# Another order of the relative and the plain attention groups within a round

### What does this kernel compute?

```python
# _L0_attn_ref: the "plain" attention
scores = jnp.einsum('bhqd,bhkd->bhqk', q, k) / np.sqrt(HEAD_DIM)
attn = jax.nn.softmax(scores, axis=-1)
out = jnp.einsum('bhqk,bhkd->bhqd', attn, v)
return residual + (out @ w_out + b_out)
...
# _L0_ffn_ref: the "relative" attention, then the experts
ac = jnp.einsum('bihd,bjhd->bhij', q, k)
bd_full = jnp.einsum('bihd,phd->bhip', q, p)
bd = bd_full[:, :, jnp.arange(Ss)[:, None], rel]
att = jax.nn.softmax((ac + bd) * scale, axis=-1)
src = src + attn_out
x2 = _layernorm(src, ln2_g, ln2_b)
sel = jax.nn.sigmoid(x2 @ sel_w)
scores, idx = jax.lax.top_k(sel, K)
...
return src + moe_out
```

### What does the change do?

The kinds of the eight groups of a round are 0, 0, 1, 0, 0, 1, 1, 1 instead of 0, 0, 1, 0, 1, 0, 1, 1, with the heads in step. The last relative group is the fifth of the round and no longer the sixth, so all steps that are counted from it stand 16 slots earlier. Every group does the same work as before. The tables become as long as the whole run, with no other effect.

```diff
-KIND = (0, 0, 1, 0, 1, 0, 1, 1)
-HEADS_OF = (0, 1, 0, 2, 1, 3, 2, 3)
+TOKENS = 4096
+ROUNDS = TOKENS // T
+KIND = (0, 0, 1, 0, 0, 1, 1, 1) * ROUNDS
+HEADS_OF = (0, 1, 0, 2, 3, 1, 2, 3) * ROUNDS
 GROUPS = 2 * NG
 NPROB = 12
-LAST_REL, LAST_PLAIN = 5, 7
+LAST_REL, LAST_PLAIN = (4,) * ROUNDS, 7
...
-        r = b + 16 * LAST_REL
+        r = b + 16 * LAST_REL[it]
         put(r + 25, "onT", it, 0)
         put(r + 27, "out", it, 0)
...
-            if KIND[g % GROUPS] == 0:
+            if KIND[g] == 0:
                 put(16 * g - 25 + 4 * h, "rot", g, h)
                 put(16 * g - 23 + 4 * h, "rot_split", g, h)
...
         def rel(g):
-            return KIND[g % GROUPS] == 0
+            return KIND[g] == 0
...
-            return g // GROUPS * NG + HEADS_OF[g % GROUPS]
+            return g // GROUPS * NG + HEADS_OF[g]
```

More of the change, by code:

```diff
@@ L34 @@
 (S1, K1), (S2, K2) = [(-float(z.real), float(z.imag) ** 2) for z in np.roots(ERF_A[::-1]) if z.imag > 0]
-KIND = (0, 0, 1, 0, 1, 0, 1, 1)
-HEADS_OF = (0, 1, 0, 2, 1, 3, 2, 3)
+TOKENS = 4096
+ROUNDS = TOKENS // T
+KIND = (0, 0, 1, 0, 0, 1, 1, 1) * ROUNDS
+HEADS_OF = (0, 1, 0, 2, 3, 1, 2, 3) * ROUNDS
 GROUPS = 2 * NG
 NPROB = 12
-LAST_REL, LAST_PLAIN = 5, 7
+LAST_REL, LAST_PLAIN = (4,) * ROUNDS, 7
 PV = (10, 10, 18, 18)
-TOKENS = 4096
 CAP = TOKENS + P
@@ L415, in rel @@
         def rel(g):
-            return KIND[g % GROUPS] == 0
+            return KIND[g] == 0
         def rel_count(g):
-            return g // GROUPS * NG + HEADS_OF[g % GROUPS]
+            return g // GROUPS * NG + HEADS_OF[g]
         def u_of(g):
-            return HEADS_OF[g % GROUPS] % 2
+            return HEADS_OF[g] % 2
         LAP = [0, 4 * P, 7 * P, 9 * P, 10 * P]
@@ L474, in _ @@
                 sp.dma_start(x_in[:, :, :], io["x"][it].rearrange("(t p) c -> p t c", p=P)).then_inc(x_loaded, 16)
-            sp.wait_ge(ring2_free, RING2["prob", GROUPS * (rounds - 1) + LAST_REL, 15] + 1)
+            sp.wait_ge(ring2_free, RING2["prob", GROUPS * (rounds - 1) + LAST_REL[-1], 15] + 1)
             sp.dma_start(keys[:, :].rearrange("d (e s) -> d e s", e=E0), io["keys"].rearrange("e d s -> d e s"))\
@@ L960, in _ @@
                     pair_turn(step)
-                    pe.wait_ge(pair_free, PAIR["proj", g // GROUPS, KIND[g % GROUPS]] + 1)
-                    gl, a = HEADS_OF[g % GROUPS], KIND[g % GROUPS]
+                    pe.wait_ge(pair_free, PAIR["proj", g // GROUPS, KIND[g]] + 1)
+                    gl, a = HEADS_OF[g], KIND[g]
                     pe.matmul(pair[:, 0, :], strip[:, gl, 0:4, :], q_hi[:, a, :], start=True, stop=False)
@@ L973, in _ @@
                         pe.wait_ge(wpu_ready, 1)
-                    head = HEADS_OF[g % GROUPS] * HG + n
+                    head = HEADS_OF[g] * HG + n
                     q = qrep[0:96, g % 3, :]
@@ L1023, in _ @@
                     if n == 0:
-                        pe.wait_ge(misc_free, MISC["v", g // GROUPS, KIND[g % GROUPS]] + 1)
+                        pe.wait_ge(misc_free, MISC["v", g // GROUPS, KIND[g]] + 1)
                         if g:
@@ L1028, in _ @@
                         ins = pe.matmul(acc[32 * h:32 * h + HD + 1, :],
-                                        vext[:, KIND[g % GROUPS], n, HG * HEADS_OF[g % GROUPS] + h, :],
+                                        vext[:, KIND[g], n, HG * HEADS_OF[g] + h, :],
                                         probs[:, (g * 16 + HG * n + h) % NPROB, :], start=n == 0, stop=n == TT - 1)
@@ L1442, in _ @@
                     after(dve.reciprocal(rden[:, :, :], o[:, :, :, HD]))
-                    gl = HEADS_OF[g % GROUPS]
-                    dst = on_tm[:, KIND[g % GROUPS], :, 32 * gl:32 * gl + 32].rearrange("p t (h d) -> p t h d", h=HG)
+                    gl = HEADS_OF[g]
+                    dst = on_tm[:, KIND[g], :, 32 * gl:32 * gl + 32].rearrange("p t (h d) -> p t h d", h=HG)
                     dve.tensor_tensor(dst, o[:, :, :, 0:HD],
```

### Where does the old version spend its time?

How to read it: one execution, slowest core, us unless ns; L and a number is a source line. 1 busy time by engine, 2 the same in 40 slices (tenths; PEclk the granted TensorE clock), 3 DMA queues, 4 the chain that set the end, 5 groups by cost and what they waited for, 6 DMA issues and landing times.

```text
span 2283.4 us, 29080 instructions
## 1 busy us (share of the span) xinstructions
PE 1868.7 (82%) x9502; PEld 1236.0 (54%) x9502; DVE 1336.1 (59%) x2792; ACT 1126.2 (49%) x1956; POOL 1016.5 (45%) x1122
## 2 busy tenths in 40 slices
PE   5999999999999989999999999899925924535474
PEld 2765566566556656655665666576515922323243
DVE  5566756766685666567566756756512434646543
ACT  1455555555555555555554555555512416656621
POOL 4332444335254433534452444435132468888324
PEclk9999999999999999999999999999967967767787
DMA  1000000000000000000000000000216732222123
GB/s 45 1 1 5 1 13 8 5 5 12 9 1 10 10 5 3 13 10 1 8 12 6 3 10 8 1 6 12 76 46 197 210 67 36 34 36 35 19 73 105
DMA packets 104047, 66.11 MB, mean 29 GB/s; under 512 B 11405, under 2 KB 98202, under 8 KB 103898
## 3 DMA queue, kind: packets, MB, share of 16 engines
q1 hardware_dynamic: 71866, 39.11, 6.2%
q0 software_dynamic: 24832, 21.58, 4.8%
q10 hardware_dynamic: 7200, 3.54, 0.6%
HBM read 35.67 MB, written 28.53 MB: 28 GB/s over the span
## 4 chain that ended last, share of the span: by engine, by line
PE 59%; DVE 14%; POOL 13%; issue 6%; SPq 4%; ACT 2%; DMA 2%; POOLq 1%; ACTq 0%; DVEq 0%
PE ring L988 10%; PE acc L1028 9%; POOL acc_all L677 9%; PE ring L1011 7%; PE ring L1016 5%; PE ring L1015 5%; PE ring L1017 5%; DVE negmax L1436 4%; PE ring L991 3%; DVE rot_a L1427 2%; DVE rot_b L1428 2%; PE misc L926 2%; SPq L508 1%; POOL xs L690 1%; PE misc L933 1%
## 5 line engine op out<-in xcount | busy, mean ns | idle before, releaser
L1436 DVE TENSOR_REDUCE negmax<-ring 128x1 f32<-128x512 f32 x1024 | 694.2, 688 | 442.1 <-PE ring L988 253.4
L744 ACT ACTIVATE probs<-ring 128x512 f32<-128x512 f32 x1024 | 603.9, 597 | 605.7 <-PE ring L1017 406.3
L988 PE MATMUL ring<-kmask,qrep 96*128 96x512 f32 x1024 | 454.5, 444 | 73.4 <-DVE negmax L1436 71.6
L1011 PE MATMUL ring<-qrep,kmask 128*128 128x512 f32 x1024 | 414.3, 405 | 9.8 <-ACT probs L744 9.4
L988 PEld LDWEIGHTS ring<-kmask,qrep 96*128 96x128 f32 x1024 | 192.8, 188 | 284.4 <-DVE negmax L1436 153.0
L626 POOL TENSOR_TENSOR rot_a<-rot_a,rot_b 128x512 f32<-128x512 f32 x128 | 163.3, 1276 | 212.6 <-DVE rot_b L1428 212.2
L1028 PE MATMUL acc<-probs,vext 128*9 128x512 f32 x2048 | 249.5, 605 | 0.1
L581 POOL TENSOR_TENSOR pool_spare<-neghalf 128x1 f32<-128x1 f32 x64 | 12.3, 193 | 515.4 <-ACT krep L737 513.1
L677 POOL DMA_INDIRECT acc_all<-ys,slots x128 | 215.3, 1682 | 45.7 <-issue 37.4
L1011 PEld LDWEIGHTS ring<-qrep,kmask 128*128 128x128 f32 x1024 | 194.6, 190 | 65.1 <-ACT qrep L753 14.6
L631 POOL TENSOR_TENSOR u_lo<-rot_a,u_hi 128x512 fp32r<-128x512 f32 x128 | 165.5, 1293 | 98.0 <-ACT u_hi L749 98.0
(11 more groups left out here) (302 smaller groups left out, 2804.2 us busy)
## 6 DMA issues: line engine op xcount, KB each, us to landing
ys<-y_tm SPq DMA_DIRECT2D x40, 256.0 KB, 2.7
zin<-xs SPq DMA_DIRECT2D x120, 64.0 KB, 2.2
zin<-xs SPq DMA_DIRECT2D x40, 66.0 KB, 1.9
zin<-xs ACTq DMA_DIRECT2D x40, 64.0 KB, 2.3
xs<-zeros SPq DMA_DIRECT2D x33, 64.0 KB, 1.5
x_in<-in_x SPq DMA_DIRECT2D x8, 256.0 KB, 2.8
xs<-xk,slots POOLq DMA_INDIRECT x128, 2.3
acc_all<-ys,slots POOLq DMA_INDIRECT x128, 3.3
```

Of the source, the lines that this page charges most:

```text
L744: act.activation(probs[:, i % NPROB, :], ring2[:, i % 2, :], ACT.Exp, scale=float(HD) ** -0.5).then_inc(ring2_free, 1)
L988: ins = pe.matmul(ring1[:, r % 2, :], qrep[0:96, g % 3, t * P:(t + 1) * P], kmask[0:96, HG * (g % 3) + h, :], start=True, stop=not rel(g))
L1011: ins = pe.matmul(ring2[:, r % 2, :], kmask[:, HG * (g % 3) + h, at_keys], qrep[:, g % 3, :], start=True, stop=not rel(g))
L1436: dve.tensor_reduce(negmax[:, g % 2, t, h:h + 1], ring1[:, r % 2, :], AX.X, ALU.max, negate=True).then_inc(ring1_free, 1)
```

### What were the times without the change?

| what | before |
|---|---|
| median of three runs | 2284.73 us |
| profiled execution, its time | 2285.16 us |
| its span | 2283.4 us |
| TensorE (PE) busy | 1868.7 us, 82% |
| VectorE (DVE) busy | 1336.1 us, 59% |
| ScalarE (ACT) busy | 1126.2 us, 49% |
| GpSimd (POOL) busy | 1016.5 us, 45% |
| first and last copy of a group's sums (64 groups) | 94.7 and 1665.2 us |

### Faster or slower?

Run time went up by 1.3%.

The kernel with the new order takes 2315.43 us (median of four runs, 2312.67 to 2318.19) against 2285.78 us before (median of four runs): a ratio of 1.0131, with a 95% interval of 1.0113 to 1.015. The profiled execution took 2316.0 us; its span is 2314.2 us, 30.8 us longer than the 2283.4 us of before.

The account below looks back on a forecast made before the run. The prediction took TensorE to bound the attention, with VectorE binding in the plain slots that the change doubles. Its sum was 2284.7 + 42 (rounds) - 15 (end) = 2312 us, range 2278 to 2340.

Parts of the forecast that it names:

- TensorE's total stays, and plain slots pair up to its harm: Whole attention: no work moves between engines, TensorE's sum stays, but slots with plain probabilities and plain maxima double.
- 6 us more a round from the larger of two loads: Each round: the larger of TensorE's and VectorE's loads, added group by group, gives 6 us more, 42 us over seven rounds.
- 0.22 us for a product of TensorE: Plain slots: two products of 0.22 us plus 0.24 us cost TensorE 0.68 us, against 0.688 us for VectorE's row maximum.
- counted them as VectorE's load: Plain slots: layer norm and choice of experts enter where VectorE binds, within some 6 us more a round.
- the last round as free: Last round: the loss of some 6 us a round was counted only for the seven rounds with a successor.
- 15 us gained at the end: End of the attention: the 16 writes to the experts' places, 16 slots earlier, overlap the last group, some 15 us less.
- The way to the other side: Rounds: queues and slack smooth VectorE's bursts, the loss falls to about nothing, kernel takes 2270 us; chance of faster 0.18.

### Why the prediction came out right, and which steps of it missed

**The forecast.** It said 2312 us, slower by 42 us in the rounds and faster by 15 us at the end. Measured were 2315.43 us; in the traces the stretch of the attention's groups grew by 42.1 us and the end of the attention became 8.7 us shorter. The agreement of 42 with 42.1 us is luck: the forecast left out the clock, which made up more than half, sized the loads too high, and counted seven rounds where eight grew.

**The main cause.** Three plain groups follow each other. TensorE has two score buffers, which VectorE frees by taking the row maxima, and few products of its own there, so it stands: from the fifth to the sixth group's sums of a round for 6.0 of 26.1 us at full clock, against 2.5 of 28.6 us before. The new order costs 17.1 us at full clock (the length less what the low clock took). The clock that TensorE is granted, 2.4 or 1.2 GHz, falls more often in the plain stretch, and that costs 25.0 us more (9.1 us lost to the clock before, 34.0 us after): 2.6 us with the order of the groups alone, and some 22 us once the layer norm and the choice of experts stand 16 slots earlier as well. With the row maxima of the plain groups read over 256 of the 512 keys, 422 ns on VectorE and not 686, the two orders were only 6.6 us apart instead of 29.7 us, and the part at full clock fell from 17.1 to 0.6 us. With the next round's preparation (statistics, scaling, first projection) moved 16 slots earlier, out of the plain stretch, and all work kept, the kernel of the new order took 2295.11 us and not 2315.43 us.

**Right: TensorE's total stays, and plain slots pair up to its harm.** It ran 9502 products before and after. With the new order of the groups alone, and the layer norm and the choice of experts at their old slots, the kernel took 2307.82 us and the groups took 17.0 us more without the clock's share.

**Mis-sized: 6 us more a round from the larger of two loads.** This term was 42 us in seven rounds. Those seven rounds grew by 33.9 us (1426.9 to 1460.8), about 4.8 us each, and about half of that was clock (18.2 us of 33.9). At full clock the loads' part was some 2.2 us a round (15.7 us in seven). The sum of loads itself comes out smaller in the traces: interval by interval, the larger of TensorE's and VectorE's busy time adds up to 191.0 us in the second round before and to 192.9 us after, some 2 us more, part of it clock. And the larger load doesn't set the length. In the interval of 26.1 us TensorE was busy for 20.1 and VectorE for 20.5 us. TensorE stood for VectorE's results, and VectorE for ScalarE's half of the projection (who waited for whom there: us in total, times, longest):

```profile
PE ring L989 <- DVE negmax L1437: 4.8, 5, 2.5
...
DVE q_lo L1409 <- ACT k_hi L731: 3.3, 2, 2.4
...
PE misc L927 <- DVE hT L1404: 1.3, 1, 1.3
```

One term of the sum was also taken too low. The forecast took 0.22 us for a product of TensorE. In the stretch of the kernel before that it read, five products fill the 1.17 us from one slot's first product to the next slot's, 0.23 us each:

```profile
900.10 0.40 PE L1011 MATMUL ring<-qrep,kmask 128*128 128x512 f32 x1
...
901.27 0.40 PE L1011 MATMUL ring<-qrep,kmask 128*128 128x512 f32 x1
```

A plain slot then costs TensorE an estimated 2 x 0.23 + 0.24 = 0.70 us, as much as the 0.69 us of VectorE's row maximum and not less.

**Missed: the clock.** The forecast held TensorE's speed constant. In the slow rounds (212 us against 206 to 208) the granted clock of the interval from the fifth to the sixth group's sums was 0.83, and it took 30.7 us where the same work took 26.1 us at 1.00. TensorE stands for some 6 us in such an interval, in pieces of at most 2.5 us. That the clock is a cause, and not a mere sign of the waits, is shown by these equal intervals and by added work: with 128 needless products in the plain groups (one in two of the sixth and the seventh group's probability products computed twice) the kernel took 2307.17 us and not 2315.43 us, as 14.1 us of clock loss went for 6.5 us of work. The Trainium skill, "TensorE: Matmul & The Clock Gate", section Terms, puts the penalty of throttled time at that time multiplied by the missing share of the clock. By that rule the trace agrees to 0.6 us: 30.7 x 0.17 = 5.2 us against 4.6 us measured.

**Missed: why the layer norm and the choice of experts hurt.** The forecast counted them as VectorE's load. With the order kept and only these steps put back 16 slots the part at full clock was the same (17.0 against 17.1 us): moved, they lengthen the intervals that they enter and shorten the one that they leave. At full clock the three intervals from the fifth to the eighth group's sums took 26.1, 25.5 and 24.8 us with the steps moved, and 24.7, 24.2 and 27.2 us with the steps put back. What moving them cost was some 22 us of clock loss (34.0 against 11.7 us). Why the clock falls more often with them there isn't shown: TensorE's idle time in the first two of these intervals differs little, 10.4 us against 9.3 us. The forecast also took the last round as free, since it prepares no successor. It grew by 8.1 us (143.6 to 151.7), and 6.8 us of it is clock (0.84 in an interval of 21.2 us, 0.83 in one of 19.8 us).

**Mis-sized: 15 us gained at the end.** The writes to the experts' places gained 8.6 us. I had reckoned with about 1 us a slot, but the last group, with nothing to prepare beside it, took 11.4 us for its 16 slots. The writes also wait for the last of the 16 weightings on ScalarE, which began at 1704.6 us, and start at 1705.8 us; all but the first few still run behind the attention, one after another.

**The way to the other side didn't come.** Queues and slack were to smooth VectorE's bursts, which would have given 2270 us. They didn't: a projection step that waited 1.76 us for ScalarE kept two ready row maxima waiting and TensorE idle for 2.52 us.

**Open.** The lighter maxima left 16.2 us of clock loss between the two orders, and moving the preparation left 26.5 us in all. Both took work from VectorE and shortened TensorE's waits for it, so the share of VectorE's load and the share of its own waits in between (for ScalarE's half of the projection) aren't told apart. TensorE also came to wait 16.2 us for GpSimd's rotations, where before it waited 9.4 us for ScalarE in the same place; no run changed that. Which of the remaining short waits brings the clock down in a given round wasn't separated. No run moved the preparation earlier and kept the choice of experts at its old slots.

### What carries over to other kernels?

Adding up, stretch by stretch, the larger of two engines' loads pointed to the stretch where this reordering hurt, but it wasn't the price: both engines stood for each other there with neither of them full. Where TensorE is thinned out, look at the granted clock of that stretch beside its busy share, and count (1 - granted clock) x length as a term of its own. Mixing heavy and light groups kept TensorE better fed here; when a reordering brings light groups together, move the other engines' side work out of them as well. A gain that is counted in slots should be priced with the length of the slots where it falls.

### What did the runs show of the hardware that I had not expected?

- The same instructions took 206.6, 212.1, 207.8 and 212.0 us in successive rounds of one execution. The low clock accounts for it: (1 - granted clock) x length in their two slow intervals is 1.7 us in the first of them and 8.5 us in the second, 6.8 us more, for the 5.5 us between them, while the six other intervals repeat within 0.1 us.
- TensorE with more work was faster: 128 added products took 8.3 us off the median (2307.17 against 2315.43 us, ratios 1.0088 and 1.0131 with intervals that don't meet). 256 took off 3.0 us, with intervals that overlap.
- In the third round the clock fell at 624.8 us, before TensorE's wait of 2.5 us in that interval (at 629.4 us). In the 17 us ahead of the fall its longest pause was 1.3 us, and it was busy for 3.1 to 4.7 us of every 5 us:

```profile
610.00:615.00 5.00, 3.75 (x19) 2.47 (x18) 3.58 (x7) 2.65 (x5) 2.87 (x5) 1.00 0.00 0
615.00:620.00 5.00, 4.74 (x31) 2.23 (x30) 2.86 (x5) 2.79 (x6) 0.00 (x0) 1.00 0.01 2
620.00:625.00 5.00, 3.11 (x19) 2.00 (x18) 4.90 (x11) 1.90 (x4) 0.00 (x0) 0.98 0.17 52
625.00:630.00 5.00, 4.38 (x9) 1.88 (x7) 1.49 (x8) 2.54 (x5) 1.02 (x1) 0.68 0.00 0
```
